# Splitting the layer-1 weight load, holding back the third and fourth key pairs, and doubling the head warm-up in a target-attention kernel

## The chip, the cores and the metric

The kernel runs on the 8 cores of one Trainium2 chip. Each core takes 128 of the 1024 users, and the cores exchange nothing. The metric is the device time of the slowest core in microseconds (us). Each core has TensorE (PE, matmuls; its weight loads are shown as PEld), VectorE (DVE), ScalarE (ACT), GpSimd (POOL) and SyncE (SP). SP does no arithmetic here: it waits on semaphores and issues DMAs. All engines of a core run their own instruction streams in order and meet only in semaphores.

## The reference

For each user there is one query vector and 200 key vectors of 128 numbers. Each (query, key) pair goes through a small network that gives a score; the scores are softmaxed over the keys that the mask keeps, and the keys are averaged with these weights.

```python
att_in = jnp.concatenate([qe, keys, qe - keys, qe * keys], axis=-1)   # 512 wide
h = jax.nn.relu(att_in @ W1 + b1)                                     # 512 -> 256
h = jax.nn.relu(h @ W2 + b2)                                          # 256 -> 128
scores = (h @ W3 + b3)[..., 0]
scores = jnp.where(mask > 0, scores, -10000.0)
probs = softmax(scores) * (mask > 0);  probs = probs / probs.sum()    # zero where nothing is kept
user_interest = jnp.einsum('bn,bnd->bd', probs, keys)                 # (1024, 128)
```

## The kernel before, in words

W1 has four blocks of 128 rows, for the query, the key, their difference and their product. Since `(q - k)` and `q * k` are linear in k for a fixed user, layer 1 becomes one 128x256 matrix per user plus one bias vector per user. The matrix is `w1_prod * q + (w1_k - w1_diff)`: DVE computes `key_weights = w1_k - w1_diff` once (line 507) and then `user_weights` for each user with one fused operation (line 539). The bias is `(w1_q + w1_diff)' q + b1`: PE computes it for all 128 users in one product, the bias product (line 705), and ACT adds `b1` (line 430).

Work goes by pairs of users, 64 pairs in a core. A pair passes these stations: DVE makes its weights (539); PE does layer 1, four matmuls of 128x200 (719, eight PE records a pair since each fp32 matmul leaves two); ACT applies bias and relu (443); the result is split in a high and a low part by ACT (452; DVE at 549 for pair 0) and DVE (556); PE does layer 2 as six matmuls (741); DVE (pairs 0 to 15) or ACT (later pairs) applies the second relu; PE makes scores for four pairs at once (759). Masking, softmax and pooling follow per group of pairs.

The order on each engine is written out by hand: a loop over steps `t` in which pair `t - lag` passes a station. For PE the lag of layer 1 is 2 and of layer 2 is 5, so PE's stream begins: warm-up matmuls, bias product, layer 1 of pairs 0, 1, 2, 3, then layer 2 of pair 0, then layer 1 of pair 4, layer 2 of pair 1 and so on. From pair 2 on, layer 1 waits for ACT to have emptied the bank of two pairs before.

DVE's stream begins: two memsets, `key_weights`, weights of pairs 0 and 1, the split of W2 (513, 516), weights of pair 2, `masked_score` (line 522, from the scalar b3), weights of pair 3, high and low part of pair 0 (549, 556).

The loads before all this: `first` holds W1's four blocks and the queries side by side, in the order q, k, diff, prod, queries (1152 columns, 576 KB). `second` holds W2, b1 and b2 (129.5 KB). The keys come in chunks (`CHUNKS`): chunks 0 to 3 are one pair each (200 KB), chunks 4 and later four pairs each (800 KB), each with a semaphore of its own. Chunk 0 is issued by ACT, everything else by SP, in this order: `first`, `second`, chunks 1 to 3, b3, w3, the mask of group 0 (four small DMAs), chunk 4, four masks, chunk 5, four masks, then the other chunks. The warm-up (`keep_warm`, line 698) multiplies a zeroed tile by itself into bank 1 of `layer2_ps`; its results are never read. `WARM_HEAD` is the number of such matmuls.

Of the kernel before, what the change touches and what calls it, by code (L numbers as in the profile page):

```python
# [27 lines left out]
P = 128  # L28
# [36 lines left out]
EARLY_HIDDEN2_BY_DVE = 16  # L65
ALSO_BY_DVE = ()

WARM_HEAD = 8
WARM_SPREAD = 9

WEIGHT_BUFS = 3
# [13 lines left out]
FIRST_CHUNKS = 4  # L85
# [6 lines left out]
def target_attention_kernel(nc, keys_t, mask, first, second, w3, b3, out):  # L92
    n_users = out.shape[1]
# [3 lines left out]
    H1 = (first.shape[1] - n_users) // 4  # L97
    HALVES = H1 // P
# [50 lines left out]
    with ExitStack() as ctx:  # L149
        def sb(name, shape, dt=F32):  # L150
            return ctx.enter_context(nc.sbuf_tensor(name, shape, dt))

        def psum(name, shape):
            return ctx.enter_context(nc.psum_tensor(name, shape, F32))

        def sem(name):
            return ctx.enter_context(nc.semaphore(name))
# [3 lines left out]
        first_sb = sb("first_sb", [P, 4 * H1 + n_users])  # L161
        w1_q, w1_k, w1_diff, w1_prod = (first_sb[:, n * H1:(n + 1) * H1] for n in range(4))
        queries = first_sb[:, 4 * H1:]
# [13 lines left out]
        biases = sb("biases", [P, HALVES, n_users])  # L177
# [27 lines left out]
        layer2_ps = psum("layer2_ps", [P, LAYER2_BUFS, 512])  # L205
        score_ps = psum("score_ps", [P, SCORE_BUFS, 512])

        first_loaded = sem("first_loaded")
        second_loaded = sem("second_loaded")
        b3_loaded = sem("b3_loaded")  # L210
        w3_loaded = sem("w3_loaded")
# [48 lines left out]
        def wait(eng, semaphore, value):  # L260

            if value > 0:
                eng.wait_ge(semaphore, value)
# [63 lines left out]
        def rows_of(dram, g, q):  # L327

            first_pair = GROUP_START[g]
            return dram[first_pair:first_pair + GROUPS[g]].rearrange("(r q) n -> q r n", q=QUADRANTS)[q]  # L330

        @block.sync
        def _(sp):
            def load_keys(c):
                a, b = CHUNK_START[c], CHUNK_START[c] + CHUNKS[c]
                sp.dma_start(keys[:, a:b].rearrange("p a b -> p (a b)"), keys_t[:, a * W:b * W]
                             ).then_inc(keys_loaded[c], 16)

            def load_mask(g):
                m = g % MASK_BUFS  # L340

                wait(sp, kept_done, g - MASK_BUFS + 1)
                for q in range(QUADRANTS):
                    sp.dma_start(mask_int[QUADRANT * q:QUADRANT * q + GROUPS[g] // QUADRANTS, m], rows_of(mask, g, q)
                                 ).then_inc(mask_loaded[m], 16)

            def spread_by_dma(g):
                s = g % SPREAD_BUFS

                sp.wait_ge(inverse_done, g + 1)  # L350
                for q in range(QUADRANTS):
                    sp.dma_start(rows_of(kept_dram, g, q),  # L352
                                 kept[QUADRANT * q:QUADRANT * q + GROUPS[g] // QUADRANTS, g % 2]
                                 ).then_inc(kept_written, 16)

                sp.wait_ge(kept_written, 16 * QUADRANTS * (g + 1))

                wait(sp, normalised, g - SPREAD_BUFS + 1)
                n = GROUPS[g] // SPREAD_PARTS
                for part in range(SPREAD_PARTS):  # L360
                    first_pair = GROUP_START[g] + part * n
                    row = kept_dram[first_pair:first_pair + n].rearrange("(o a) n -> o (a n)", o=1)
                    sp.dma_start(spread[:, s, part * n * ROW:(part + 1) * n * ROW], row.to_broadcast([P, n * ROW])
                                 ).then_inc(spread_loaded[s][part], 16)

            sp.dma_start(first_sb[:], first).then_inc(first_loaded, 16)
            sp.dma_start(second_sb[:], second).then_inc(second_loaded, 16)
            for c in range(1, FIRST_CHUNKS):
                load_keys(c)
            sp.dma_start(b3_sb[:], b3.to_broadcast([P, 1])).then_inc(b3_loaded, 16)  # L370

            sp.wait_ge(window_cleared, 1)
            sp.dma_start(w3_window[:, MOST_ROWS - 1:MOST_ROWS], w3).then_inc(w3_loaded, 16)

            sp.wait_ge(masks_cleared, 1)
            load_mask(0)
            for c in range(FIRST_CHUNKS, CHUNKS_BEFORE_SPREADS):
                load_keys(c)
                if 0 < c - FIRST_CHUNKS + 1 < MASK_BUFS:
                    load_mask(c - FIRST_CHUNKS + 1)  # L380
            for g in range(N_GROUPS):
                if g < FIRST_BY_PE:
                    spread_by_dma(g)

                first_chunk = CHUNKS_BEFORE_SPREADS + g * CHUNKS_PER_SPREAD
                for c in range(first_chunk, min(first_chunk + CHUNKS_PER_SPREAD, len(CHUNKS))):
                    load_keys(c)
                if g + MASK_BUFS < N_GROUPS:
                    load_mask(g + MASK_BUFS)

            sp.wait_ge(normalised, FIRST_BY_PE - 1)
            sp.dma_start(out[:, 0:2 * EARLY_PAIRS], pooled[:, 0:2 * EARLY_PAIRS]).then_inc(out_stored, 16)
            sp.wait_ge(normalised, N_GROUPS)
            sp.dma_start(out[:, 2 * EARLY_PAIRS:], pooled[:, 2 * EARLY_PAIRS:]).then_inc(out_stored, 16)

            sp.wait_ge(out_stored, 16 * 2)
# [22 lines left out]
        def _(act):  # L419
# [7 lines left out]
            act.wait_ge(second_loaded, 16)  # L427
            act.wait_ge(bias_product_done, 1)
            for h in range(HALVES):
                nc.scalar.activation(biases[:, h], layer2_ps[:, 0, h * n_users:(h + 1) * n_users],  # L430
                                     ACT.Identity, bias=b1_sb[:, h:h + 1]).then_inc(bias_done, 1)
            act.wait_ge(bias_done, HALVES)

# [68 lines left out]
        def _(dve):  # L502
            nc.vector.memset(hidden2[:, 0, 0:P], 0.0).then_inc(warm_operand_ready, 1)
            nc.vector.memset(w3_window[:], 0.0).then_inc(window_cleared, 1)

            dve.wait_ge(first_loaded, 16)
            nc.vector.tensor_tensor(key_weights[:], w1_k, w1_diff, ALU.subtract).then_inc(key_weights_ready, 1)

            dve.wait_ge(key_weights_ready, 1)
# [184 lines left out]
        def _(pe):  # L694
            def keep_warm(bank, n):

                for _ in range(n):
                    nc.tensor.matmul(bank[:, 0:P], hidden2[:, 0, 0:P], hidden2[:, 0, 0:P], start=True, stop=True)

            def bias_product():  # L700

                pe.wait_ge(first_loaded, 16)
                for h in range(HALVES):
                    for w in (w1_q, w1_diff):
                        last = nc.tensor.matmul(layer2_ps[:, 0, h * n_users:(h + 1) * n_users],  # L705
                                                w[:, h * P:(h + 1) * P], queries, start=w is w1_q, stop=w is w1_diff)
                last.then_inc(bias_product_done, 1)

            def layer1(pair):
# [87 lines left out]
            pe.wait_ge(warm_operand_ready, 1)  # L797
            keep_warm(layer2_ps[:, 1], WARM_HEAD)
            bias_product()
            for t in range(STEPS):  # L800
                for pair in pairs_at(t, LAG_LAYER1):
# [9 lines left out]
            for _ in range(WARM_SPREAD):  # L811
                nc.tensor.matmul(layer2_ps[:, 0], w2_high[:, 0], hidden1_high[:, 0].rearrange("p h n -> p (h n)")[:, 0:512],
                                 start=True, stop=True)
# [36 lines left out]
```

## Time and profile before

| | us |
|---|---|
| median of 3 runs | 197.33 (197.31 to 197.88) |
| the profiled execution | 197.07 |
| its span (slowest core, core 7) | 195.3 |
| spans of the other cores | 191.6 to 194.7 |
| PE busy | 184.7 (95%) |
| DVE busy | 176.1 (90%) |
| ACT busy | 170.2 (87%) |
| mean granted TensorE clock, core 7 | 0.985 |

The span runs from the first to the last instruction of a core as the hardware profiler recorded it; the device time of the same execution is 1.8 us longer. "Busy" is the union of an engine's instruction intervals. PEclk is the granted TensorE clock in shares of 2.4 GHz, so 0.50 is 1.2 GHz. In the profile's second part, 40 slices of 4.9 us, PE is busy at 9 tenths or more in every slice but the first two (7 and 4 tenths, with PEclk at 9 and 8 tenths) and the last two (6 and 0 tenths).

### The profile page before, as it was taken

Reading aid. Unit: us, or ns where it says so; the run is one execution under the profiler, and the core shown is the slowest. Engines: PE = TensorE matmul, PEld = TensorE weight load, DVE = VectorE, ACT = ScalarE, POOL = GpSimd, SP = SyncE. Lnnn points to the kernel's source line nnn. Section 1 sums busy time; section 2 is a strip of 40 time slices with the busy share of each in tenths; the row PEclk is TensorE's granted clock in tenths of the full one; section 3 lists DMA queues with packets and bytes.
Section 4 is the critical chain, followed back from the end, with each engine's and each line's share of the span. In section 5 each row is a group of like instructions: output and inputs, shape, how many; then the busy total and the mean of one; then the engine's idle time right before and its main releaser. Section 6 shows DMA issues by size and latency. Waiting matters only on the chain.

```text
span 195.3 us, 3695 instructions; the slowest of 8 cores (191.6 to 195.3 us)
## 1 busy us (share of the span) xinstructions
PE 184.7 (95%) x1077; PEld 165.9 (85%) x1077; DVE 176.1 (90%) x536; ACT 170.2 (87%) x433; POOL 7.8 (4%) x12
## 2 busy tenths in 40 slices
PE   7499999999999999999999999999999999999960
PEld 7389998989898998989898989988998989898430
DVE  0479998999989999899999999999999999988785
ACT  3159997979789899989999899989998999898575
POOL 2000000000000000000000000000000000000173
PEclk9879999999999999999999999999999999999997
DMA  6899999997370005700170028200760075002740
GB/s 134 231 284 299 333 330 343 337 328 232 69 273 4 0 6 76 264 0 5 44 291 5 7 27 201 117 3 3 88 254 3 3 138 204 0 0 30 178 149 3
DMA packets 7892, 25.86 MB, mean 132 GB/s; under 512 B 1480, under 2 KB 2240, under 8 KB 7872
## 3 DMA queue, kind: packets, MB, share of 16 engines
q1 hardware_dynamic: 7728, 25.41, 44.6%
q10 hardware_dynamic: 144, 0.20, 0.6%
q8 instruction: 9, 0.15, 0.3%
q14 instruction: 11, 0.09, 0.1%
HBM read 25.46 MB, written 0.16 MB: 131 GB/s over the span
## 4 chain that ended last, share of the span: by engine, by line
PE 82%; DMA 8%; POOL 2%; ACT 2%; issue 2%; DVE 1%; SPq 1%; POOLq 0%; ACTq 0%; DVEq 0%
PE layer_ps L719 44%; PE layer_ps L741 32%; PE score_ps L759 6%; DMA spread<-kept_dram 4%; DMA first_sb<-first 4%; POOL spread L405 2%; ACT hidden L443 1%; PE layer_ps L705 1%; DMA kept_dram<-kept 1%; POOLq L149 0%; SPq L352 0%; ACT spread L466 0%; DVE kept L597 0%; DVE spread L623 0%; ACT exps L475 0%
## 5 line engine op out<-in xcount | busy, mean ns | idle before, releaser
L443 ACT ACTIVATE hidden<-layer_ps,biases 128x200 f32<-128x200 f32 x256 | 92.5, 494 | 10.4 <-PE layer_ps L719 10.3
L719 PE MATMUL layer_ps<-keys,user_weights 128*128 128x200 f32 x512 | 99.6, 339 | 0.3 <-ACT hidden L443 0.3
L719 PEld LDWEIGHTS layer_ps<-keys,user_weights 128*128 128x128 f32 x512 | 88.7, 192 | 10.0 <-issue 6.7
L556 DVE TENSOR_TENSOR hidden_low<-hidden,hidden_high 128x800 fp32r<-128x800 f32 x62 | 61.3, 988 | 1.0 <-ACT hidden_high L452 0.8
L452 ACT CAST hidden_high<-hidden 128x800 fp32r<-128x800 f32 x61 | 57.7, 946 | 0.6
L539 DVE SCALAR_TENSOR_TENSOR user_weights<-first_sb,key_weights 128x256 f32<-128x256 f32 x128 | 56.0, 480 | 0.8 <-PE layer_ps L719 0.8
L741 PE MATMUL layer_ps<-hidden_high,w_high 128*128 128x400 f32 x124 | 51.5, 416 | 0.0
L741 PE MATMUL layer_ps<-hidden_low,w_high 128*128 128x400 f32 x124 | 42.8, 345 | 0.0
L741 PE MATMUL layer_ps<-hidden_high,w_low 128*128 128x400 f32 x124 | 42.7, 344 | 0.0
L458 ACT ACTIVATE hidden<-layer_ps,second_sb 128x400 f32<-128x400 f32 x48 | 33.5, 697 | 1.5 <-PE layer_ps L741 1.5
L623 DVE SCALAR_TENSOR_TENSOR spread<-keys,spread 128x200 f32<-128x200 f32 x98 | 31.7, 363 | 0.8 <-DMA spread<-kept_dram 0.8
L741 PEld LDWEIGHTS layer_ps<-hidden_high,w_high 128*128 128x128 f32 x124 | 23.4, 189 | 0.7 <-issue 0.7
L741 PEld LDWEIGHTS layer_ps<-hidden_high,w_low 128*128 128x128 f32 x124 | 23.4, 189 | 0.0
L741 PEld LDWEIGHTS layer_ps<-hidden_low,w_high 128*128 128x128 f32 x124 | 23.3, 188 | 0.0
L759 PE MATMUL score_ps<-hidden,w_window 128*32 128x400 f32 x128 | 14.1, 511 | 0.0
L405 POOL TENSOR_TENSOR spread<-spread,keys 128x400 f32<-128x400 f32 x7 | 6.5, 955 | 183.9 <-DVE spread L623 182.8
L565 DVE TENSOR_SCALAR hidden<-layer_ps,second_sb 128x400 f32<-128x400 f32 x16 | 10.1, 633 | 1.9 <-PE layer_ps L741 1.1
L597 DVE SCALAR_TENSOR_TENSOR kept<-mask_int,exps 128x200 f32<-128x200 int32 x18 | 6.4, 384 | 2.9 <-ACT exps L475 2.8
L623 DVE DVE_READ_ACCUMULATOR spread<-keys,spread 128x1 f32 x98 | 8.3, 84 | 0.0
L475 ACT ACTIVATE exps<-score_ps,minus_top 128x200 f32<-128x200 f32 x18 | 7.7, 444 | 0.0
L466 ACT ACTIVATE spread<-spread 128x200 f32<-128x200 f32 x14 | 5.0, 362 | 2.7 <-POOL spread L405 2.7
L759 PEld LDWEIGHTS score_ps<-hidden,w_window 128*32 128x32 f32 x128 | 2.5, 108 | 4.6 <-issue 4.6
(45 smaller groups left out, 63.6 us busy)
## 6 DMA issues: line engine op xcount, KB each, us to landing
keys<-keys_t SPq DMA_DIRECT2D x15, 800.0 KB, 17.4
spread<-kept_dram SPq DMA_DIRECT2D x28, 402.0 KB, 7.5
keys<-keys_t SPq DMA_DIRECT2D x3, 200.0 KB, 7.7
first_sb<-first SPq DMA_DIRECT2D x1, 576.0 KB, 6.9
mask_int<-mask SPq DMA_DIRECT2D x28, 3.1 KB
kept_dram<-kept SPq DMA_DIRECT2D x28, 3.1 KB
keys<-keys_t ACTq DMA_DIRECT2D x1, 200.0 KB, 7.1
second_sb<-second SPq DMA_DIRECT2D x1, 129.5 KB, 7.3
```

The costliest lines, as they stand in the source:

```text
L405: nc.gpsimd.tensor_tensor(spread_of(pair), spread_of(pair), keys[:, pair], ALU.mult).then_inc(products_done, 1)
L443: last = nc.scalar.activation(hidden1[:, b, h, users(s)], layer1_ps[:, ps, h, users(s)], ACT.Relu, bias=biases[:, h, user:user + 1])
L452: nc.scalar.copy(hidden1_high[:, b], hidden1[:, pair % HIDDEN1_BUFS]).then_inc(high1_by_act, 1)
L458: nc.scalar.activation(hidden2[:, pair % HIDDEN2_BUFS], layer2_ps[:, pair % LAYER2_BUFS, 0:W], ACT.Relu, bias=b2_sb[:, 0:1]).then_inc(hidd ...
L475: nc.scalar.activation(exps[:, g % 2, s], score_ps[:, g % SCORE_BUFS, users(s)], ACT.Exp, bias=minus_top[:, g % 2, s:s + 1], accum_out=exp ...
L539: last = nc.vector.scalar_tensor_tensor(out=user_weights[:, b, s], in0=w1_prod, scalar=queries[:, user:user + 1], in1=key_weights[:], op0= ...
L556: nc.vector.tensor_tensor(hidden1_low[:, b], hidden1[:, pair % HIDDEN1_BUFS], hidden1_high[:, b].bitcast(F32), ALU.subtract).then_inc(low1 ...
L565: nc.vector.tensor_scalar(hidden2[:, b], layer2_ps[:, pair % LAYER2_BUFS, 0:W], b2_sb[:, 0:1], 0.0, ALU.add, ALU.max).then_inc(hidden2_by_ ...
L623: last = nc.vector.scalar_tensor_tensor(out=weights_of_keys[:, users(s)], in0=keys[:, pair, users(s)], scalar=1.0, in1=weights_of_keys[:, ...
L719: last = nc.tensor.matmul(layer1_ps[:, ps, h, users(s)], user_weights[:, b, s, h * P:(h + 1) * P], keys[:, pair, users(s)], start=True, st ...
L741: last = nc.tensor.matmul(layer2_ps[:, ps, 0:W], w[:, h], x[:, h], start=(n == 0), stop=(n == len(parts) - 1))
L759: last = nc.tensor.matmul(score_ps[QUADRANT * q:QUADRANT * (q + 1), g % SCORE_BUFS, 0:W], w3_window[:, MOST_ROWS - 1 - row:MOST_ROWS - 1 - ...
```

## The change

`first` comes in two transfers: columns from H1 on (w1_k, w1_diff, w1_prod and the queries, 448 KB) and then w1_q (128 KB), with a semaphore each. DVE's `key_weights` waits for the first of them only. SP issues both, then `second` and key chunk 1, and then waits until the first transfer has landed; chunks 2 and 3, b3, w3, masks and all later loads are issued behind that wait. The bias product runs w1_diff first, for both halves, and w1_q behind a wait for the second transfer; each half now has a bank of its own (`layer2_ps[:, h]`), since both accumulations are open at once. The warm-up has sixteen matmuls instead of eight.

```diff
-WARM_HEAD = 8
+WARM_HEAD = 16
...
-            sp.dma_start(first_sb[:], first).then_inc(first_loaded, 16)
+            sp.dma_start(first_sb[:, H1:], first[:, H1:]).then_inc(weights1_loaded, 16)
+            sp.dma_start(first_sb[:, 0:H1], first[:, 0:H1]).then_inc(query_weights_loaded, 16)
             sp.dma_start(second_sb[:], second).then_inc(second_loaded, 16)
-            for c in range(1, FIRST_CHUNKS):
+            load_keys(1)
+
+            sp.wait_ge(weights1_loaded, 16)
+            for c in range(2, FIRST_CHUNKS):
                 load_keys(c)
             sp.dma_start(b3_sb[:], b3.to_broadcast([P, 1])).then_inc(b3_loaded, 16)
...
-                nc.scalar.activation(biases[:, h], layer2_ps[:, 0, h * n_users:(h + 1) * n_users],
+                nc.scalar.activation(biases[:, h], layer2_ps[:, h, 0:n_users],
...
-            dve.wait_ge(first_loaded, 16)
+            dve.wait_ge(weights1_loaded, 16)
             nc.vector.tensor_tensor(key_weights[:], w1_k, w1_diff, ALU.subtract).then_inc(key_weights_ready, 1)
...
-                pe.wait_ge(first_loaded, 16)
-                for h in range(HALVES):
-                    for w in (w1_q, w1_diff):
-                        last = nc.tensor.matmul(layer2_ps[:, 0, h * n_users:(h + 1) * n_users],
-                                                w[:, h * P:(h + 1) * P], queries, start=w is w1_q, stop=w is w1_diff)
+                pe.wait_ge(weights1_loaded, 16)
+                for w in (w1_diff, w1_q):
+                    if w is w1_q:
+                        pe.wait_ge(query_weights_loaded, 16)
+                    for h in range(HALVES):
+                        last = nc.tensor.matmul(layer2_ps[:, h, 0:n_users], w[:, h * P:(h + 1) * P], queries,
+                                                start=w is w1_diff, stop=w is w1_q)
                 last.then_inc(bias_product_done, 1)
```

SP's queue of DMA issues is the first place where the order changes. Before, from the first row on (`keys` 128x400 are the one-pair chunks, 128x1600 the four-pair chunks, `b_sb` is b3 and `w_window` is w3):

```order
L366 DMA first_sb<-first 128x1152
L367 DMA second_sb<-second 128x259
L336 DMA keys<-keys_t 128x400 x3
L370 DMA b_sb<-b 128x1
L373 DMA w_window<-w 128x1 [waits window_cleared]
L344 DMA mask_int<-mask 2x400 [waits masks_cleared]
L344 DMA mask_int<-mask 2x400 x3
L336 DMA keys<-keys_t 128x1600
```

SP's queue of DMA issues at the same place, after the change:

```order
L367 DMA first_sb<-first 128x896
L368 DMA first_sb<-first 128x256
L369 DMA second_sb<-second 128x259
L337 DMA keys<-keys_t 128x400
L337 DMA keys<-keys_t 128x400 [waits weights1_loaded]
L337 DMA keys<-keys_t 128x400
L375 DMA b_sb<-b 128x1
L378 DMA w_window<-w 128x1 [waits window_cleared]
L345 DMA mask_int<-mask 2x400 [waits masks_cleared]
L345 DMA mask_int<-mask 2x400 x3
L337 DMA keys<-keys_t 128x1600
```

Nothing has changed places with anything else, but one more issue stands at the head, and everything from the second `keys` row on now stands behind a wait for the first transfer.

PE's stream is the second place. Before, from the warm-up to layer 1 of pair 1:

```order
L698 MATMUL layer_ps<-hidden 128x128 [waits warm_operand_ready]
L698 MATMUL layer_ps<-hidden 128x128 x7
L705 MATMUL layer_ps<-first_sb 128x128 [waits first_loaded]
L705 MATMUL layer_ps<-first_sb 128x128 x3
L719 MATMUL layer_ps<-keys,user_weights 128x200 [waits weights_ready,keys_loaded0]
```

PE's stream at the same place, after the change:

```order
L703 MATMUL layer_ps<-hidden 128x128 [waits warm_operand_ready]
L703 MATMUL layer_ps<-hidden 128x128 x15
L712 MATMUL layer_ps<-first_sb 128x128 [waits weights1_loaded]
L712 MATMUL layer_ps<-first_sb 128x128
L712 MATMUL layer_ps<-first_sb 128x128 [waits query_weights_loaded]
L712 MATMUL layer_ps<-first_sb 128x128
L726 MATMUL layer_ps<-keys,user_weights 128x200 [waits weights_ready,keys_loaded0]
```

Eight matmuls are added ahead of the bias product, and the bias product has a second wait in its middle, with layer 1 of pair 0 queued behind it. DVE's and ACT's streams keep their order; only the semaphore of DVE's first wait has changed.

## Rows read from the trace of the kernel before

**Rows 1.** Spans of three of the eight cores.

```profile
core 1: 191.6 us, clock 0.993
...
core 2: 194.7 us, clock 0.985
...
core 7: 195.3 us, clock 0.985
```

**Rows 2.** Timeline of PE, core 7: start, duration, instruction, records, [idle before <-releaser].

```profile
1.06 3.78 PE L698 MATMUL layer_ps<-hidden 128*128 128x128 f32 x16 [1.06 <-DVE hidden L503]
7.66 1.42 PE L705 MATMUL layer_ps<-first_sb 128*128 128x128 f32 x8 [2.82 <-DMA first_sb<-first]
9.13 4.27 PE L719 MATMUL layer_ps<-keys,user_weights 128*128 128x200 f32 x16
13.67 2.95 PE L719 MATMUL layer_ps<-keys,user_weights 128*128 128x200 f32 x16 [0.27 <-ACT hidden L443]
16.31 0.49 PE L741 MATMUL layer_ps<-hidden_high,w_high 128*128 128x400 f32 x1
...
17.55 0.67 PE L719 MATMUL layer_ps<-keys,user_weights 128*128 128x200 f32 x3
```

**Rows 3.** Timeline of PE, core 1.

```profile
5.80 1.16 PE L705 MATMUL layer_ps<-first_sb 128*128 128x128 f32 x8 [1.09 <-DMA first_sb<-first]
7.27 2.94 PE L719 MATMUL layer_ps<-keys,user_weights 128*128 128x200 f32 x16 [0.31 <-DVE user_weights L539]
10.48 2.94 PE L719 MATMUL layer_ps<-keys,user_weights 128*128 128x200 f32 x16 [0.27 <-DVE user_weights L539]
13.13 0.49 PE L741 MATMUL layer_ps<-hidden_high,w_high 128*128 128x400 f32 x1
```

**Rows 4.** Stretches, core 7: PE, PEld, DVE, ACT, POOL busy; PEclk, DMA share, GB/s.

```profile
2.00:5.00 3.00, 2.84 (x14) 2.54 (x12) 0.00 (x0) 0.66 (x2) 0.00 (x0) 1.00 1.06 222
5.00:6.00 1.00, 0.00 (x0) 0.00 (x0) 0.00 (x0) 0.00 (x0) 0.00 (x0) 1.00 0.50 76
...
9.00:11.00 2.00, 1.95 (x7) 1.90 (x7) 1.97 (x6) 0.63 (x2) 0.00 (x0) 0.50 1.00 361
```

**Rows 5.** Timeline of SP's DMA issues, core 7: start and duration of the issue.

```profile
0.74 0.38 SPq L366 DMA_DIRECT2D first_sb<-first  x1
...
1.65 1.78 SPq L336 DMA_DIRECT2D keys<-keys_t  x3
3.47 0.68 SPq L370 DMA_DIRECT2D b_sb<-b  x1
4.19 0.73 SPq L373 DMA_DIRECT2D w_window<-w  x1
4.97 1.89 SPq L344 DMA_DIRECT2D mask_int<-mask  x4
6.90 0.36 SPq L336 DMA_DIRECT2D keys<-keys_t  x1
```

**Rows 6.** DMA issues until 30 us, core 7: median us to landing; line 336 alone.

```profile
keys<-keys_t SPq DMA_DIRECT2D x3, 200.0 KB, 7.7
...
second_sb<-second SPq DMA_DIRECT2D x1, 129.5 KB, 7.3
b_sb<-b SPq DMA_DIRECT2D x1, 0.5 KB, 7.1
...
DMA to landing us min/median/max: 5.8/14.9/27.3
```

**Rows 7.** Timeline of DVE, core 2, then the layer-2 row of its PE.

```profile
13.35 0.15 DVE L522 TENSOR_SCALAR masked_score<-b_sb 128x1 f32<-128x1 f32 x1 [1.97 <-DMA b_sb<-b]
13.41 0.87 DVE L539 SCALAR_TENSOR_TENSOR user_weights<-first_sb,key_weights 128x256 f32<-128x256 f32 x2
...
14.81 0.99 DVE L556 TENSOR_TENSOR hidden_low<-hidden,hidden_high 128x800 fp32r<-128x800 f32 x1
...
16.24 0.49 PE L741 MATMUL layer_ps<-hidden_high,w_high 128*128 128x400 f32 x1
```

More of the change, by code:

```diff
@@ L206, in target_attention_kernel @@
         score_ps = psum("score_ps", [P, SCORE_BUFS, 512])
-        first_loaded = sem("first_loaded")
+        weights1_loaded = sem("weights1_loaded")
+        query_weights_loaded = sem("query_weights_loaded")
         second_loaded = sem("second_loaded")
```

## The prediction

> **What bounds the kernel now.** I read the spans of the cores first, since the slowest core is the metric, then PE's timeline over the first 18 us, since the edit touches nothing later, then the stretches with the granted clock, and last SP's issues and DVE's waits. From the third slice on PE has no gaps worth a name, so everything that the head of the program wastes is added to the end one for one. The spans show it: core 1 ends at 191.6 and its first layer-2 matmul starts at 13.13; core 2 ends at 194.7 with 16.24; core 7 ends at 195.3 with 16.31 [rows 1 to 3, 7]. Span less start is 178.5, 178.5 and 179.0. I call that start T, and the sum is T + 178.7 (between the three) + 1.8, the profiled execution's 197.07 less its span of 195.3. For core 7 that gives 196.8, and its own tail of 179.0 gives 197.1; the median of the runs shown, 197.33, is 0.26 above the profiled execution, which I count as spread.
>
> What makes T on core 7: the warm-up ends at 4.84 and PE idles 2.82 us until `first` is there at 7.61; the bias product takes 1.42; layer 1 of pair 0 starts at 9.13 and T follows 7.18 later [rows 2]. On core 1 the bias product starts at 5.80, layer 1 starts at 7.27, and T follows 5.86 later [rows 3]. The 1.32 between 7.18 and 5.86 is the clock: core 7 runs at PEclk 0.50, 1.2 GHz, from 9 to 11 us [rows 4], after an idle stretch of 2.82; core 1, idle for 1.09 only [rows 3], keeps 2.4 GHz. Two quantities therefore set T: when the first weights land, and whether PE's idle stretch costs the clock.
>
> **The change part by part.**
>
> *Less data ahead of the weights.* In front of the landing at 7.61 stand 576 KB of `first` and the 200 KB of key chunk 0, which ACT issues at the same time. Now it is 448 and 200: 648 of 776 KB, or 0.835. The traffic fills about 2.0 to 7.6, so 5.6 x 0.165 = 0.9 us less: landing at 6.7. The bounds: the rate drops to 76 GB/s between 5 and 6 us [rows 4]. If the transfer is through before this dip it lands near 5.3; if the dip catches its last pieces all the same, nothing is won and it lands at 7.6. I take 6.7.
>
> *The second piece.* w1_q comes right behind; by bytes it is there when all of `first` was there before, 7.6. The nearest row is `second`: issued 0.44 behind `first`, it lands at 1.18 + 7.3 = 8.5 [rows 6], 0.9 behind it. So pieces in one queue follow each other at 0.9 us, the same as 6.7 to 7.6.
>
> The Trainium skill speaks against this split: "DMA: Bandwidth & Descriptors", section "Bandwidth" (Measured), says to batch transfers to 1 MiB or more, and another section ("Anatomy of one DMA", given there for the path through GpSimd) gives each a fixed cost of about 2.0 us. An estimate with it, paid in a row, puts w1_q at 8.7, layer 1 at 9.3 and T at 15.2. The trace does not agree: `second` is 0.9 behind, not 2.
>
> *Start of layer 1.* DVE needs `key_weights` and two user weights: on core 1 from 5.80 to 7.27, 1.47 us after the data [rows 3]. That gives 6.7 + 1.5 = 8.2. PE has half the bias product left when w1_q lands: 7.6 + 1.16 / 2 = 8.2. Both meet, so the wait added in the middle of the bias product costs nothing while w1_q is at most 0.9 behind, and what it is later beyond that in full, since layer 1 of pair 0 is queued behind it. Before: 9.13. Two banks instead of one cost nothing: same matmuls, same ACT operations.
>
> *Sixteen warm-up matmuls.* Eight leave 16 records in 3.78 us, 0.236 each [rows 2], against 1.16 for the 8 records of the bias product on core 1, 0.145 each [rows 3]. So the warm-up runs at the slow rate although the row's PEclk still reads 1.00. Sixteen more records take 16 x 0.145 = 2.3 us if the clock rises when they begin, 3.8 if it never does: the warm-up ends between 7.1 and 8.6. With 0.8 to 1.0 for the bias product behind it, PE is ready for layer 1 between 8.0 and 9.6. I take 8.3, near the warm end, since core 1 shows the fast rate right behind its eight. So the extra work is hidden by the wait for the data on the slow cores and costs up to 1.3 if the clock stays low. On fast cores it may delay PE by 1 or 2 us, but these have 3 us to spare.
>
> *What it buys.* PE has hardly an idle stretch left before the bias product (2.82 before, at most about 0.5 now, plus up to 0.9 inside the bias product), less than the 1.09 that core 1 had with its clock kept. So I count 2.4 GHz and 5.86 to T: 8.3 + 5.86 = 14.2 on core 7, against 16.31. One unlucky core of eight that drops all the same pays the 1.32 and has T = 15.5, inside the range below.
>
> In the Trainium skill, "TensorE: Matmul & The Clock Gate", Part 1, says that the warm-up budget is a time and not a number of matmuls, and that how the stretches fall against the start varies from run to run. By it eight more matmuls only matter as activity that closes the gap. The trace agrees so far that cores of one run differ: 1.2 GHz on core 7, 2.4 on core 1.
>
> *What is late next: b3.* DVE cannot make the weights of pair 3 before `masked_score`, which waits for b3. On core 2 b3 came at 13.3 after a wait of 1.97, and the chain behind it (weights, high part, low part) ended at 14.81 + 0.99 = 15.8, 2.45 after b3 and 0.44 before that core's T [rows 7]. This part doesn't shrink with the clock. The change issues b3 after the landing and two key issues: 6.7 + 2 x 0.59 = 7.9 instead of 3.47 [rows 5]. But the same bytes stand ahead of it in the queue, and on core 7 these run until about 10. So b3 lands about when it did, 10.6 (3.47 + 7.1) [rows 5, 6] to 13.3. T by b3 is 13.1 to 15.8 over the cores, and the slowest counts.
>
> *And chunk 4.* Layer 1 of pair 4 stands 1.24 behind T [rows 2]. Chunk 4 is issued at 6.90 now; after the change at 6.7 + 1.18 (two chunks) + 0.68 + 0.73 + 1.89 = 11.2 [rows 5]. Its landing took 5.8 [rows 6], mostly behind other data. Alone, 800 KB at the 361 GB/s of rows 4 are 2.3, and from issue to first traffic it is 1.3 (0.74 to about 2.0), so 3.6 is the other end. It lands at 14.8 to 17.0, and that allows T = 13.6 to 15.8. Before, 6.90 + 5.8 = 12.7 was far ahead of 17.55. Masks, w3 and later chunks are shifted too, but pair 8 comes some 10 us later than pair 4, and scores later than pair 4.
>
> *The sum.* PE's own path gives T = 14.2; b3 and chunk 4 allow 13.1 to 15.8 on single cores, and the worst of eight is likely in the upper half. I take T = 15.2: 15.2 + 178.7 + 1.8 = **195.7 us**, 1.6 below the median.
>
> **The rivals.**
>
> *The full gain.* Neither b3 nor chunk 4 is late on any core; T = 14.2, so 194.7. For it: core 7 does not wait for b3 at all now, and core 1 reaches 13.13 in the old order. Against it: core 2's 1.97 [rows 7].
>
> *The wait moves to the loads.* The dip holds the first transfer to about 7.6 or b3 comes half a microsecond later than on core 2: T = 16.2, the clock gain swallowed, 196.7. This is also what "the change doesn't do what it says" would look like: less data ahead, the same landing. For it: landings of single pieces spread by microseconds over the cores.
>
> *Slower: SP's wait starves layer 1 of pair 4.* With the landing at 7.6, chunk 4 is issued at 12.1. If it takes 5.8 it lands at 17.9, T is worth 16.7 and the time is 197.2. If it takes the 7.7 of the small chunks [rows 6] it lands at 19.8, T 18.6, 199.1. It decides from a landing of 17.6 on, the moment at which pair 4 starts now. Against it: the queue will be nearly empty then.
>
> **How the numbers follow.** Forecast 45%, full gain 22%, loads in the way 23%, slower by starving 10%. The range from 194.5 to 197.3 holds the first three and the mild half of the last, and leaves some 15% out. About 0.3%, 0.6 us, is what a measurement of this kernel can tell from no change. Below 196.7 lie the first two and a little of the third: 70% faster. The rest of the third and some of the fourth are within it, 21%; slower 9%.
>
> **What would show it.** In PE's timeline the idle time before the bias product falls below 1.1 us on the slow cores, PEclk stays 1.00 over 9 to 11 us, and layer 1 of pair 0 starts near 8.3. T on the slowest core is near 15.2, and what stands before it is a wait of `masked_score` for b3 or of layer 1 for chunk 4. SP's second `keys` issue stands at the landing, near 6.7, and chunk 4's near 11. The prediction is wrong if PEclk still shows 0.50 for microseconds on most cores, if the first transfer lands as late as 7.6, or if span less T is no longer 178.5 to 179.

## The result and the profile after

| | before | after |
|---|---|---|
| median of 20 executions | 197.42 us (196.97 to 198.28) | 208.15 us (196.27 to 223.76) |
| ratio, with 95% interval, of the executions that count | 1 | 0.996 [0.9943, 0.9978] |
| profiled execution / its span | 197.07 / 195.3 | 197.59 / 195.8 |

In 10 of the 20 executions of the changed kernel, and in none of before, a pair or a die (four) of the cores was granted a lower clock for most of the run (218 to 224 us), so the ratios leave such executions out, and where a chip gave hardly any others only the heads of the profiles are compared, up to the start of layer 1 of pair 4. By the ratio the change is worth 0.8 us, a time of about 196.6; the forecast was 195.7. The profiled execution, 197.59, is one of the two longest of the ten that count, so it shows well what can be lost, and more than a typical one loses.

Spans and granted clock of four cores after:

```profile
core 1: 192.7 us, clock 0.996
...
core 3: 192.2 us, clock 0.995
...
core 6: 192.3 us, clock 0.995
core 7: 195.8 us, clock 0.990
```

The spread over the cores is as wide as before [rows 1]: 192.2 to 195.8. PE's timeline on core 7 after (start, duration, instruction, records, idle before and its releaser), against [rows 2]:

```profile
1.05 5.37 PE L703 MATMUL layer_ps<-hidden 128*128 128x128 f32 x32 [1.05 <-DVE hidden L508]
7.35 0.71 PE L712 MATMUL layer_ps<-first_sb 128*128 128x128 f32 x4 [0.92 <-DMA first_sb<-first]
8.25 0.71 PE L712 MATMUL layer_ps<-first_sb 128*128 128x128 f32 x4 [0.19 <-DMA first_sb<-first]
8.82 2.94 PE L726 MATMUL layer_ps<-keys,user_weights 128*128 128x200 f32 x16
12.03 2.95 PE L726 MATMUL layer_ps<-keys,user_weights 128*128 128x200 f32 x16 [0.27 <-ACT hidden L448]
14.70 0.46 PE L748 MATMUL layer_ps<-hidden_high,w_high 128*128 128x400 f32 x1
...
18.46 1.62 PE L726 MATMUL layer_ps<-keys,user_weights 128*128 128x200 f32 x8 [2.39 <-DMA keys<-keys_t]
```

The idle stretch ahead of the bias product is down from 2.82 to 0.92; the first sixteen records of layer 1 take 2.94 us, not 4.27; layer 2 (T) starts at 14.70 instead of 16.31, 1.6 earlier. Then PE is out of work at about 16.1 and waits 2.39 us for keys: layer 1 of pair 4 starts at 18.46, and before it was 17.55. The chain of waits of that core (start, duration, what) goes back from there to the first transfer:

```profile
0.74 6.56 DMA first_sb<-first
...
7.32 0.33 SPq L337
...
8.16 0.43 SPq L375
...
8.64 0.43 SPq L378
...
9.11 0.41 SPq L345
...
10.63 7.79 DMA keys<-keys_t
18.42 0.04 issue
18.46 1.62 PE layer_ps L726 x8
```

No matmul stands in it before 18.46. The end of core 7 hangs on the landing of the first piece at 7.30, on what SP issues after it, and on the 7.79 us that key chunk 4 takes from issue to landing. SP's issues on core 7 after (start and duration), against [rows 5]:

```profile
2.10 6.02 SPq L337 DMA_DIRECT2D keys<-keys_t  x3
8.16 0.43 SPq L375 DMA_DIRECT2D b_sb<-b  x1
8.64 0.43 SPq L378 DMA_DIRECT2D w_window<-w  x1
9.11 1.48 SPq L345 DMA_DIRECT2D mask_int<-mask  x4
10.63 0.36 SPq L337 DMA_DIRECT2D keys<-keys_t  x1
```

The 6.02 of the first row is the new wait and three key issues; chunk 4 goes out at 10.63 instead of 6.90. What the DMA engines of core 7 then move, in stretches of 1 us (PE, PEld, DVE, ACT and POOL busy; PEclk, DMA share, GB/s last):

```profile
11.00:12.00 1.00, 0.76 (x5) 0.45 (x3) 0.00 (x0) 1.00 (x4) 0.00 (x0) 1.00 0.33 13
12.00:13.00 1.00, 0.97 (x6) 1.00 (x7) 0.81 (x3) 1.00 (x4) 0.00 (x0) 1.00 0.63 58
13.00:14.00 1.00, 1.00 (x8) 1.00 (x7) 0.97 (x3) 0.97 (x3) 0.00 (x0) 1.00 0.48 77
14.00:15.00 1.00, 1.00 (x7) 0.97 (x6) 1.00 (x3) 1.00 (x5) 0.00 (x0) 1.00 1.00 237
```

For 3 us and more behind its issue only 13 to 77 GB/s are moved. On a core whose first piece lands early nothing of this shows. Core 6, same view of PE:

```profile
7.16 1.06 PE L712 MATMUL layer_ps<-first_sb 128*128 128x128 f32 x8
8.05 2.87 PE L726 MATMUL layer_ps<-keys,user_weights 128*128 128x200 f32 x16
...
15.09 1.18 PE L726 MATMUL layer_ps<-keys,user_weights 128*128 128x200 f32 x6
```

There the first piece was in SBUF at 4.9, the warm-up until 7.32 is what PE is busy with, and no wait for keys follows.

### The profile page after: what moved, and what is told of

Same layout as the page of the kernel before. It is cut to its first block, busy times and chain, and to the rows that moved or that the text cites. A ratio compares the mean times of both kernels' runs of the same rounds, so it can differ in the third digit from the quotient of the medians.

```text
span 195.8 us, 3728 instructions; the slowest of 8 cores (192.2 to 195.8 us)
## 1 busy us (share of the span) xinstructions
PE 185.1 (95%) x1093; PEld 166.1 (85%) x1093; DVE 175.7 (90%) x536; ACT 170.7 (87%) x433; POOL 7.8 (4%) x12
## 4 chain that ended last, share of the span: by engine, by line
PE 83%; DMA 7%; POOL 3%; SPq 2%; DVE 1%; issue 1%; ACT 1%; POOLq 0%; ACTq 0%; DVEq 0%
PE layer_ps L726 43%; PE layer_ps L748 34%; PE score_ps L766 6%; DMA keys<-keys_t 4%; DMA first_sb<-first 3%; POOL spread L410 3%; SPq L345 1%; DVE spread L628 1%; POOLq L149 0%; SPq L337 0%; ACT spread L471 0%; DVE kept L602 0%; ACT exps L480 0%; SPq L375 0%; SPq L378 0%
## 5 line engine op out<-in xcount | busy, mean ns | idle before, releaser
L448 ACT ACTIVATE hidden<-layer_ps,biases 128x200 f32<-128x200 f32 x256 | 92.5, 494 | 11.2 <-PE layer_ps L726 11.1
L726 PE MATMUL layer_ps<-keys,user_weights 128*128 128x200 f32 x512 | 98.4, 336 | 2.7 <-DMA keys<-keys_t 2.4
L726 PEld LDWEIGHTS layer_ps<-keys,user_weights 128*128 128x128 f32 x512 | 87.3, 189 | 12.4 <-issue 7.1
L766 PE MATMUL score_ps<-hidden,w_window 128*32 128x400 f32 x128 | 14.1, 511 | 0.0
L570 DVE TENSOR_SCALAR hidden<-layer_ps,second_sb 128x400 f32<-128x400 f32 x16 | 10.1, 631 | 3.5 <-PE layer_ps L748 3.0
```

What stands on the lines that cost most here:

```text
L448: last = nc.scalar.activation(hidden1[:, b, h, users(s)], layer1_ps[:, ps, h, users(s)], ACT.Relu, bias=biases[:, h, user:user + 1])
L570: nc.vector.tensor_scalar(hidden2[:, b], layer2_ps[:, pair % LAYER2_BUFS, 0:W], b2_sb[:, 0:1], 0.0, ALU.add, ALU.max).then_inc(hidden2_by_ ...
L726: last = nc.tensor.matmul(layer1_ps[:, ps, h, users(s)], user_weights[:, b, s, h * P:(h + 1) * P], keys[:, pair, users(s)], start=True, st ...
L766: last = nc.tensor.matmul(score_ps[QUADRANT * q:QUADRANT * (q + 1), g % SCORE_BUFS, 0:W], w3_window[:, MOST_ROWS - 1 - row:MOST_ROWS - 1 - ...
```

## The experiments

**What is compared.** The theory after the result: the longer warm-up gives the whole gain, and SP's wait gives part of it back, since chunk 4 is then issued 3.7 us later. The rivals: that the split gives the gain, that the wait costs nothing and slow landings would have come anyway, or that it is b3 that is late. All heads (what happens up to the start of layer 1 of pair 4) are in one table, each entry the worst of the eight cores in one profile, in us: T, the start of the first layer-2 matmul; start of layer 1 of pair 4 (P4; the end of a core followed 177.2 to 178.1 behind it after the change, 177.2 to 177.7 before); latest landing of chunk 4 and of b3; cores on which layer 1 of pair 4 waits for keys.

| kernel | edit | T | P4 | chunk 4 | b3 | waiting |
|---|---|---|---|---|---|---|
| before | | 16.31 | 17.55 | 15.7 | 13.3 | 0 |
| e1_warm16 | 16 warm-up | 14.79 | 16.19 | 15.1 | 12.1 | 0 |
| f3_warm16 | the same | 15.35 | 16.55 | 15.5 | 12.8 | 0 |
| g4_warm16 | the same | 14.85 | 16.25 | 16.2 | 11.7 | 0 |
| e2_split | split | 16.65 | 17.89 | 15.1 | 12.8 | 0 |
| g1_split | the same | 15.81 | 17.20 | 15.5 | 12.5 | 0 |
| e3_wait | wait | 17.02 | 18.46 | 18.4 | 13.5 | 0 |
| g2_split_wait | split, wait | 15.87 | 17.25 | 15.2 | 12.0 | 0 |
| g3_warm16_wait | 16, wait | 15.20 | 17.63 | 17.6 | 12.5 | 4 |
| after | all three | 14.83 | 18.46 | 18.4 | 12.3 | 3 |
| e7_after | the same | 14.75 | 15.99 | 15.9 | 12.2 | 3 |
| f1_after | the same | 15.95 | 17.15 | 15.9 | 13.4 | 2 |
| e4_nowait | 16, split | 14.62 | 15.97 | 14.8 | 12.1 | 0 |
| e8_nowait | the same | 15.16 | 16.49 | 14.9 | 12.6 | 0 |
| f2_nowait | the same | 14.60 | 16.00 | 15.3 | 12.0 | 0 |
| e5_keys_first | all, chunk 4 first | 14.28 | 15.53 | 14.2 | 8.5 | 0 |
| e6_nowait_keys_first | the same, no wait | 14.43 | 15.68 | 14.1 | 10.7 | 0 |
| f4_keys_first | the same | 14.77 | 16.17 | 13.9 | 10.1 | 0 |

Three things limit the table. Each row is one profile, and repeats of one kernel differ by 0.4 to 2.5 in P4. A wait is counted from about 0.1 us of idle PE; just below that, layer 1 of pair 4 starts 0.04 to 0.05 behind the landing of chunk 4 on core 0 of `after` (16.22), core 0 of g4 (16.16) and cores 4 and 7 of e3 (18.42, 17.22), which costs each of them 0.2. And in f2 and f4 the worst P4 are on cores whose granted clock is down to 0.81 from about 12 us on; the four cores at 1.00 have at most 15.46 and 15.35.

**Sixteen warm-up matmuls alone** (e1, f3, g4), an edit of before:

```diff
-WARM_HEAD = 8
+WARM_HEAD = 16
```

> The kernel before with sixteen warm-up matmuls and nothing else. Theory A (the gain is the clock, the loss is SP's wait, which makes key chunk 4 late): PEclk stays 1.00 over 8 to 12 us on the slow cores, the first layer-2 matmul of the slowest core starts at 15.0 to 15.8 (16.3 before), chunk 4 is not waited for, and the time is 195.5 to 196.3, a ratio of 0.990 to 0.995, so better than the changed kernel's 0.996. Rival B (the changed kernel's gain comes from the smaller first transfer): no gain, 1.000.

> The kernel before with sixteen warm-up matmuls alone. Theory A: nearly the whole gain, layer 1 of pair 4 at about 16.2, ratio 0.991 to 0.996; the split adds 0.2 to 0.5 us to it in the version without the wait. Rival B (the gain needs the split): 0.998 to 1.000.

> Sixteen warm-up matmuls alone, for comparison within one job. Theory A: 0.9898 to 0.9932 as in the last job, the fastest of the four.

Measured: f3 has a ratio of **0.9915 [0.9898, 0.9932]**, 195.01 to 195.78 against a median of 197.3, so 1.7 us. All three heads have the clock gain on every core. The ratios of the first chip point elsewhere: e1 1.0085 [1.0023, 1.0147], and, of the experiments below, e2 0.9945 [0.9906, 0.9984], e3 0.9988 [0.9945, 1.003] and e4 0.9941 [0.9897, 0.9984]. By them the split gains and the warm-up loses. But on that chip the granted clock falls to 0.81 in stretches from 14 to 20 us on in every kernel (median of before 202.83), and the ends of the cores lie 179.4 to 186.3 behind the start of layer 1 of pair 4, against 177.2 to 178.1 in f3 and in `after`. A spread of 7 us behind the head hides differences of 1 us in it, so I go by f3; whether the longer warm-up itself lengthens these stretches stays open. PE's timeline of f3 on core 7:

```profile
1.05 5.71 PE L698 MATMUL layer_ps<-hidden 128*128 128x128 f32 x32 [1.05 <-DVE hidden L503]
7.58 1.16 PE L705 MATMUL layer_ps<-first_sb 128*128 128x128 f32 x8 [0.81 <-DMA first_sb<-first]
9.05 2.94 PE L719 MATMUL layer_ps<-keys,user_weights 128*128 128x200 f32 x16 [0.31 <-DVE user_weights L539]
...
16.55 1.51 PE L719 MATMUL layer_ps<-keys,user_weights 128*128 128x200 f32 x8
```

The data is no earlier than before, 7.5, and the row of layer 1 still has its 2.94. The one line is enough for the clock, and with chunk 4 issued at 6.93 no core waits for keys.

**The split and the two banks alone** (e2, g1): after with 8 warm-up matmuls and without SP's wait.

```diff
-WARM_HEAD = 16
+WARM_HEAD = 8
-            sp.wait_ge(weights1_loaded, 16)
             for c in range(2, FIRST_CHUNKS):
```

> The kernel before with the split of the first transfer and the bias product in two banks, eight warm-up matmuls, no wait on SP. Theory A: in the changed kernel the first piece landed at 7.3 on the slow cores, hardly before the 7.2 to 7.8 of the whole, so the split brings 0 to 0.3 us: ratio 0.998 to 1.000, PEclk 0.50 again on most cores. Rival B: landing at 6.7, layer 1 of pair 0 about 0.9 earlier, ratio 0.995.

> The split alone (eight warm-up matmuls, no wait on SP), again, where the clock may be undisturbed. Theory A: the first piece lands 0.3 to 0.7 us before the whole did on the slow cores (6.3 to 6.9 against 7.2 to 7.8), the half-clock stretch stays, layer 1 of pair 4 on the slowest core at 17 to 17.9: ratio 0.995 to 1.000.

Measured: the later landing of each pair of cores (0 and 1, 2 and 3, and so on) is at 6.3 to 6.9, mean 6.6 in e2 and 6.7 in g1; in the three runs of whole weights above it is 7.0 to 7.5, mean 7.2. So the smaller piece is worth 0.5 to 0.6. It buys little by itself, because the clock is still low: T follows the start of layer 1 by up to 7.65 us in e2 and 7.48 in g1, against 5.78 to 5.95 with the longer warm-up in e1. In g1 the slow stretch shows as PEclk 0.50 (core 2 from 8.4 to 11.8 us). In e2 PEclk reads 1.00, as it does over the slow warm-up [rows 4], and the records tell it: on core 3, 24 records of layer 1 take 6.11 us, 0.25 each, against 0.18 in a row of 16 in 2.94. By the heads the rival that the split gives the gain falls: worst P4 17.89 and 17.20, against 17.55 before.

**SP's wait alone** (e3), an edit of before:

```diff
-            for c in range(1, FIRST_CHUNKS):
+            load_keys(1)
+            sp.wait_ge(first_loaded, 16)
+            for c in range(2, FIRST_CHUNKS):
```

> The kernel before with SP's wait for the first transfer put behind key chunk 1, nothing else. Theory A: chunk 4 is issued at about 10.5 to 11 and lands at 16 to 18.5 on the slow cores; layer 1 of pair 4 would start at 17.5 without the wait, so PE waits up to 1 us for it: 197.4 to 198.4, ratio 1.000 to 1.005. Rival C (the wait helps the first transfer to land, since less stands in the queues): ratio 0.995 to 0.998 and a landing below 7 us on the slow cores.

Measured: the later landings of the pairs are 6.9 to 7.6, mean 7.2. Holding the keys back does not bring the weights in sooner. Chunk 4 lands as late as 18.4. PE on core 4 of e3:

```profile
7.60 2.08 PE L707 MATMUL layer_ps<-first_sb 128*128 128x128 f32 x8 [2.76 <-DMA first_sb<-first]
9.47 6.09 PE L721 MATMUL layer_ps<-keys,user_weights 128*128 128x200 f32 x24
...
18.46 0.90 PE L721 MATMUL layer_ps<-keys,user_weights 128*128 128x200 f32 x3
```

The records are slow here too (24 in 6.09 us, with PEclk reading 1.00), and this core comes to pair 4 only as chunk 4 lands at 18.42: a landing at the same moment as on core 7 of the changed kernel, where PE is idle for 2.39, costs about 0.2 here.

**The changed kernel without the wait** (e4, e8, f2), and the changed kernel again beside it (e7, f1). The edit is the one line:

```diff
-            sp.wait_ge(weights1_loaded, 16)
```

> The changed kernel without SP's wait. Theory A: chunk 4 is issued near 7 again and never waited for; the slowest core is then held by PE's own path or by b3 at 14.7 to 15.8: 195.2 to 196.3, ratio 0.989 to 0.995, at least 0.5 us below the changed kernel. Rival C (the wait is harmless, what lands late is late for another reason): the same 0.996 as the changed kernel.

> The changed kernel again, for comparison within one job. Theory A: chunk 4 issued at 10 to 10.7 and landed at 16 to 18.5 on the slow cores of each pair of cores, with a wait of PE for it of 0.4 to 2.5 us on two or three cores; time against before 0.994 to 0.998.

> The changed kernel without SP's wait, again, for comparison within one job. Theory A: 0.5 to 1.5 us faster than the changed kernel, ratio to before 0.989 to 0.993; no wait for chunk 4; first layer-2 matmul of the slowest core at 14.3 to 14.9. Rival C (wait harmless): equal to the changed kernel.

> The changed kernel beside three variants in one job; the earlier jobs ran where the granted clock fell to 0.81 in long stretches of every kernel, so only their first 15 us could be compared. Theory A (clock gained, partly given back by the late chunk 4): ratio 0.994 to 0.998; layer 1 of pair 4 on the slowest core at 16 to 18.5, behind a wait for keys.

> The changed kernel without SP's wait. Theory A: layer 1 of pair 4 on the slowest core at 15.8 to 16.5 with no wait for keys (15.97 and 16.49 so far), 1.0 to 1.7 us before the 17.55 of the kernel before: ratio 0.990 to 0.995. Rival C (the wait costs nothing on the whole): equal to the changed kernel within 0.2 us.

Measured: in every profile of the changed kernel two or three cores wait for keys (e7: 0.21, 0.47, 0.44; f1: 0.48, 0.39), in none without the wait. The mean of the worst P4 is 17.2 against 16.2, three profiles each, and the ranges overlap (15.99 to 18.46, 15.97 to 16.49). The wait for keys alone sets the worst core in the first profile only: in e7 core 6 is as late without it, and in f1 it is b3. DVE's timeline of f1 on core 6:

```profile
13.44 0.15 DVE L527 TENSOR_SCALAR masked_score<-b_sb 128x1 f32<-128x1 f32 x1 [2.60 <-DMA b_sb<-b]
13.51 0.87 DVE L544 SCALAR_TENSOR_TENSOR user_weights<-first_sb,key_weights 128x256 f32<-128x256 f32 x2
...
14.90 0.99 DVE L561 TENSOR_TENSOR hidden_low<-hidden,hidden_high 128x800 fp32r<-128x800 f32 x1
```

T follows at 15.95, 7.22 behind layer 1. Without the wait it happens too (e8, core 3: b3 at 12.6, T 6.78 behind), so b3 is a second load that can be late with the wait (latest 12.2 to 13.4 in the three profiles) and without it (12.0 to 12.6). f1 and f2 gave one execution each that counts, 195.64 and 194.96 us. That is too few to rest anything on, and it does not support the theory: on this chip the changed kernel's one time equals f3's median, 195.64.

**The wait under other warm-ups** (g3 against g4, g2 against g1). g3 is before with 16 warm-up matmuls and e3's edit, g2 the changed kernel with 8.

> The kernel before with sixteen warm-up matmuls and SP's wait, no split. Theory A: the whole of first lands at 7.2 to 7.6 on the slow cores, chunk 4 is issued near 11 and lands at 16.5 to 18.5, and layer 1 of pair 4, ready at 15.7 to 16.5, waits for it: ratio 0.995 to 1.000, slower than sixteen warm-up matmuls alone by 0.5 to 1.5 us. Rival C: equal to it.

> The changed kernel with eight warm-up matmuls: split and wait. Theory A: as the split alone, but chunk 4 lands at 16 to 18.5 on the slow cores, so its worst core is up to 1 us later: ratio 0.997 to 1.004, slower than the split alone by 0.2 to 1 us. Rival C (the wait is harmless or helps): equal to or below the split alone.

Measured: g3 and g4 differ by the wait alone. Four cores of g3 wait for keys (1.21, 0.86, 0.69, 0.41). In g4 only core 0 meets a late chunk 4 (issued at 6.60, landed at 16.16, a cost of 0.2), and the worst P4 is 17.63 against 16.25. PE of g3 on core 3, then of g4 on core 2, the worst core of each:

```profile
9.24 2.94 PE L721 MATMUL layer_ps<-keys,user_weights 128*128 128x200 f32 x16 [0.31 <-DVE user_weights L541]
...
17.63 0.70 PE L721 MATMUL layer_ps<-keys,user_weights 128*128 128x200 f32 x2 [0.86 <-DMA keys<-keys_t]
```

```profile
8.84 2.94 PE L719 MATMUL layer_ps<-keys,user_weights 128*128 128x200 f32 x16 [0.31 <-DVE user_weights L539]
...
16.25 1.81 PE L719 MATMUL layer_ps<-keys,user_weights 128*128 128x200 f32 x8
```

In stretches of those two cores (busy time of the engines, granted clock, share of the DMA engines, GB/s last), g3 first:

```profile
10.00:11.00 1.00, 1.00 (x7) 1.00 (x7) 0.96 (x4) 0.07 (x1) 0.00 (x0) 1.00 0.17 56
11.00:12.00 1.00, 1.00 (x7) 0.87 (x6) 0.34 (x1) 1.00 (x4) 0.00 (x0) 1.00 0.08 1
12.00:13.00 1.00, 0.73 (x5) 0.58 (x4) 0.45 (x2) 1.00 (x4) 0.00 (x0) 1.00 0.38 24
```

```profile
10.00:11.00 1.00, 1.00 (x8) 1.00 (x7) 1.00 (x5) 0.47 (x2) 0.00 (x0) 1.00 0.88 351
11.00:12.00 1.00, 0.78 (x5) 0.47 (x3) 0.84 (x4) 1.00 (x4) 0.00 (x0) 1.00 1.07 403
12.00:13.00 1.00, 0.95 (x6) 0.98 (x7) 0.97 (x2) 1.00 (x4) 0.00 (x0) 1.00 0.93 326
```

The wait leaves a hole: chunks 2 and 3 have landed by 10.9, chunk 4 is issued at 11.06 only, and three microseconds in which g4 moves 326 to 403 GB/s are nearly empty. With 8 warm-up matmuls (g2, g1) the wait costs nothing: 17.25 against 17.20, no core waits. So it matters mainly once PE is early.

**Chunk 4 ahead of the small loads** (e5 with the wait; e6 and f4 without). b3 and w3 go ahead of the wait, chunk 4 directly behind chunk 3, the first two masks after it (an excerpt; the lines of b3, w3 and mask 0 are gone from their old places):

```diff
+            sp.dma_start(b3_sb[:], b3.to_broadcast([P, 1])).then_inc(b3_loaded, 16)
+            sp.wait_ge(window_cleared, 1)
+            sp.dma_start(w3_window[:, MOST_ROWS - 1:MOST_ROWS], w3).then_inc(w3_loaded, 16)
             sp.wait_ge(weights1_loaded, 16)
-            for c in range(2, FIRST_CHUNKS):
+            for c in range(2, FIRST_CHUNKS + 1):
                 load_keys(c)
...
+            load_mask(0)
+            load_mask(1)
```

> The changed kernel, its wait kept, with SP's order changed: b3 and w3 issued before the wait, chunk 4 directly behind chunk 3, masks 0 and 1 behind chunk 4. Theory A (chunk 4 is late because SP gets to its issue late): chunk 4 is issued 0.9 us behind the first landing instead of 3.3, lands by 14 to 16.2 on the slow cores instead of 16.2 to 18.4, and PE's wait for it is at most 0.7 us; at least 0.5 us faster than the changed kernel in the same job. Rival D (it is late because the 4-byte loads of b3 and w3 stand ahead of it): the same, but then b3's landing falls to about 9 as well and in the version without the wait the order matters too.

> The order of the previous one without the wait. Theory A: chunk 4 at 11.5 to 14.5, b3 at 8.5 to 10, so no wait of DVE for b3; PE's own path alone sets the first layer-2 matmul, 5.8 to 5.9 us behind layer 1 of pair 0, 14.2 to 14.7 on the slowest core: 0.3 to 0.5 us below the version that only drops the wait. Rival D: the 4-byte loads now delay the key chunks behind them, and layer 1 of pair 1 or 2 waits instead: no gain or a loss.

> No wait, sixteen warm-up matmuls, the split, b3 and w3 issued ahead of key chunk 2 and chunk 4 ahead of the masks. Theory A: layer 1 of pair 4 at 15.5 to 15.7, ratio 0.988 to 0.993, the fastest of the four by 0.2 to 0.6 us, since b3 (landed at 10.0 to 10.9 there, 10.1 to 12.8 in the version without the new order) no longer holds DVE. Rival E (the head's gains below 16 us are given back later in the program): all four within 0.2 us.

Measured: with the wait kept, e5 has the best head of all, worst P4 15.53, b3 by 8.5 and chunk 4 by 14.2 on every core. SP's issues of e5 on core 6, its worst:

```profile
2.59 0.43 SPq L372 DMA_DIRECT2D b_sb<-b  x1
3.06 0.43 SPq L374 DMA_DIRECT2D w_window<-w  x1
6.45 1.28 SPq L337 DMA_DIRECT2D keys<-keys_t  x3
7.78 3.23 SPq L345 DMA_DIRECT2D mask_int<-mask  x8
```

So in this profile the wait as such does no harm; what did is the queue behind it. Chunk 4 goes out at 7.30, and chunk 2 is now the late one: PE waits 0.71 for it. Chunk 4 lands on that core at 14.2, 6.9 after its issue, with chunks 2 and 3 ahead of it. All times of f4 are with the lower clock named at the start (a ratio of 1.1096), and e5 and e6 have none without it, so what this head is worth in time is open. The largest gain that was measured with a steady clock is that of f3's single line, 0.9915.

## Why the prediction was wrong

The step that failed is the bound on the landing of chunk 4: at most 5.8 us after its issue, and 7.79 on the slowest core, so that layer 1 of pair 4 started 3.76 behind T there and not 1.24. Step by step:

*The clock: right in its effect, not in its condition.* With the longer warm-up no core has a stretch at 1.2 GHz in layer 1, and T follows layer 1 by 5.78 to 6.06 instead of up to 7.48. But the working made PE's idle stretch the condition, with core 1's 1.09 us as one that keeps the clock. Core 5 of before was idle for less and is slow all the same:

```profile
5.70 2.08 PE L705 MATMUL layer_ps<-first_sb 128*128 128x128 f32 x8 [0.86 <-DMA first_sb<-first]
7.57 4.28 PE L719 MATMUL layer_ps<-keys,user_weights 128*128 128x200 f32 x16
```

In g1, with 8 warm-up matmuls, core 4 was idle for 0.06 ahead of the bias product and its first 16 records of layer 1 still take 4.24. So closing the idle stretch is not enough by itself; that sixteen matmuls sufficed on every core was in part luck. The warm-up was cheaper than bounded: it ends at 6.25 to 7.72, not 7.1 to 8.6. In the Trainium skill, "TensorE: Matmul & The Clock Gate", Part 1, makes the warm-up a matter of time and says that its length in matmuls varies; the trace agrees, since 32 equal records take 5.2 us on core 0 and 6.7 on core 1 of one run.

*Start of layer 1: right in form.* Landing plus 1.5: 7.30 + 1.5 = 8.8, and it is 8.82. The wait inside the bias product cost 0.19 on core 7, hidden behind DVE.

*The landing at 6.7: mis-sized.* The term was 0.9 for the smaller piece. The experiments have 0.5 to 0.6 on the later core of a pair, and core 7 of the profiled execution only 0.3 (7.61 to 7.30). The mean over the later cores of the pairs is 6.7 in the twelve profiles with the split, but the slowest of eight counts. The second piece of 128 KB lands 0.9 us behind the first on core 7 and 0.4 on cores 0 and 2, so it brings no price of its own; the rule of the Trainium skill, "DMA: Bandwidth & Descriptors", section "Bandwidth", to batch transfers to 1 MiB or more did not decide here.

*Chunk 4: the step that failed.* The issue came near where the working had it (10.63 against 11.2), by two errors against each other: the first piece landed 0.6 later, and SP needed 3.33 us from there to chunk 4 instead of 4.48. The landing was bounded by 3.6 to 5.8 after the issue, on the ground that most of 5.8 was time behind other data; it took 7.79 on core 7, and 5.9 to 6.4 on the three other late cores. The 5.8 was no upper end in the trace of before either: it is core 7's own value, and on the other seven cores chunk 4 took 7.2 to 10.3. With 18.42 in the prediction's own condition, T is worth 18.42 - 1.24 = 17.2 and the sum 197.7: the profiled 197.59. The rival "SP's wait starves layer 1 of pair 4" names this mechanism, with 7.7 as its harder case, and I gave it 10% because "the queue will be nearly empty then". It was nearly empty (13 GB/s over 11 to 12 us on core 7), and on core 7 that did not help: the lower end of the working let traffic begin 1.3 us after the issue and run at 361 GB/s; it reached 237 only from 14 us on, 3.4 after the issue. On the mean of the eight cores the emptier queue did help, 5.9 us from issue to landing against 7.4 in f3, but by less than the issue was later (9.4 against 6.1). What made the first 3 us slow on core 7, the small mask loads just ahead or other cores' traffic, no run separates.

*T = 15.2: near, and no longer what counts.* The worst T is 14.83, but the sum T + 178.7 needs pair 4 to start 1.24 behind T. On core 7 it is 3.76, and its span less T is 181.1, outside the 178.5 to 179 that the prediction named as its own sign of being right.

*b3: about right in size.* Landing 9.2 to 12.3 (forecast 10.6 to 13.3) and T 2.5 behind it: 12.3 + 2.5 = 14.8 on core 0, where T is 14.83. In f1 it came at 13.41, just outside, and T at 15.95.

*The typical execution.* The executions that count lie at 196.6, 0.9 above the forecast's 195.7; with the forecast's own tail that is a worst P4 near 17.3 instead of 16.4. Warm-up alone, 0.9915, gives 195.6, and its profile has 16.55. Which part of the 0.9 is keys and which is b3 in executions without a profile stays open; both were seen (first profile, f1). It is argued from the heads and not shown in time that SP's wait makes the difference: the two ratios are from different chips, and on f3's chip the one time of the changed kernel is no worse than f3's.

## What to carry to other kernels

A wait on the issuing engine holds back everything behind it, and the price is at the load that is needed next, counted in its full time from issue to landing on the slowest core, not in its bytes. Where a head is sped up, list again which load comes next and by when it must be issued, and take the slowest core for it; here the same wait cost next to nothing as long as PE was late. Take a bound for such a landing from all cores of a trace: here the one core that was read had the shortest of eight. Reserve a held queue for what must really be last, and put what is needed first directly behind the wait.

## What the runs showed of the hardware

- The landing of the same first transfer differs by 0.7 to 2.4 us between the two cores of a pair, in every kernel (after: 7.3 and 5.3, 7.0 and 5.5, 6.9 and 5.4, 7.3 and 4.9), and which core is the later one changes from run to run.
- Holding key chunks 2 and 3 back did not bring the weights in sooner: 6.77 with and 6.71 without the wait (means of the later core of each pair, four profiles of the split with it and five without).
- An 800 KB chunk (chunk 4) took 4.8 to 7.8 us from issue to landing when SP's wait had let the queue run down (after), against 6.5 to 9.4 with data ahead of it (f3). So what is ahead of it on its own core explains the smaller part; the rest I did not take apart.
- Loads of 4 bytes spread over 128 partitions are not quick: b3 took 6.3 to 10.1 us from issue to landing in the kernel before and 2.8 to 4.2 after.
